# Silu in one table function against tanh and two products, in the gate of a shared feed-forward block

## The chip, the cores and the metric

The kernel runs on one core of a Trainium2 chip. The metric is the device time of one execution in microseconds (us). Every time below is for this one core.

## What is computed

An adaptive-layer-norm block on an input of 2 x 2048 x 256: layer norm and modulation, a Mamba-like selective scan (96 channels, 16 states) with its residual, again layer norm and modulation, and then a feed-forward block with a routed part (8 experts, one each token) and a shared part. The change touches only the shared part:

```python
def _silu(x):
    return jax.nn.silu(x)
...
shared = jax.nn.silu(x @ shared_gate_w) * (x @ shared_up_w) @ shared_down_w
return (shared + routed_sum).reshape(orig_shape)
```

Here `x` has 4096 rows (32 tiles of 128), the gate and up weights are 256 x 512 and the down weight is 512 x 256. silu(x) is x times sigmoid(x), which is the same as 0.5 x (1 + tanh(x/2)).

## The kernel before

Semaphores and the order of the code on each engine set the order of all work; there is no scheduler. The program has a prologue, a **walk** over the sequence in 4 chunks of 512 steps, an **end** part, routing (which token goes to which expert), and a routed part of 39 tiles.

**The walk** has 24 slots a chunk. In each slot one state tile is scanned: DVE multiplies (L1028), DVE scans (L1033, 128x512), POOL multiplies the result (L550), PE sums it (L1385), PE broadcasts for a later slot (L1376) once the scan has left the PSUM bank, and ACT makes the decays `dA` of the next tile with Exp (L715, `decays`).

Beside the scan, the walk does the shared feed-forward of the chunk before, one tile of 128 tokens every three slots. A tile goes through these steps, each in a later slot; the names are those of the slot constants (`IN_T` to `RES`):

- PE transposes the normalised rows (L1429). ACT copies them to bf16 as the high part `hT` (L742), and DVE makes the low part from the same PSUM bank (L1078).
- PE makes the gate product into PSUM bank 4 and the up product into bank 5 (L1435, L1436, L1437 with `hT`), and the router's logits (L1447). DVE copies the logits to `LG` (L1082).
- ACT makes `sg` from the gate (L745, slot constant `TANH`), and DVE makes `av` from `sg`, up and gate (L1088, L1089).
- PE transposes `av` (L1442). ACT copies it as `aT` high (L739), and DVE makes its low part (L1074).
- PE makes the down product (L1435 to L1437 with `aT`), and DVE adds it to `R` (L1092). The down product of one tile waits for the semaphore `lgc` of the next tile, which L1082 sets.

Engines take their instructions strictly in program order. On ACT the order in a slot is: `decays`, then (in some slots) `aT` copy, `hT` copy and `sg`, then (in chunks 1 and 2, every other slot) L769, which cuts an expert weight piece into bf16. So between the `sg` of one tile and the `hT` copy of another there is always one Exp of `decays`.

18 tiles go through `ffn_slot` in the walk (2 in chunk 1, 8 in chunk 2, 8 in chunk 3). The last 14 go through `end_step` after the last scan: `sg` at L792 and `av` at L1165, L1166. The routed part makes its gate with Silu (L826) and one product (L1270).

ACT computes a function from a table set that has to be active. Where the next function isn't in the active set, the build puts an ACT_TABLE_LOAD ahead of the instruction. In this program Exp and Tanh follow one another with no load between them; Exp and Silu do not. Copy and Identity never have a load.

The shared down weight is scaled when it is cut to bf16 (`high_parts` L757 on ACT, `low_parts` L1095 on DVE): by 0.5 before, since `av` holds (tanh + 1) x gate x up.

Of the kernel before, what the change touches and what calls it, by code (L numbers as in the profile page):

```python
# [7 lines left out]
ALU = mybir.AluOpType  # L8
# [81 lines left out]
def flat(ap):  # L90
    return ap.rearrange("p a n -> p (a n)")


def adaln_block(nc, x, lnw, lnb, inW, convw, convb, xW, dtW, dtb, alog, dpar, outW, rW, guW, dnW,
                sgW, suW, sdW, cond, wmod, consts, selc, out):
    ctx = ExitStack()
    with ctx:
# [251 lines left out]
        def gate_bank(q):  # L349

            return 0 if q % 2 else 4
# [264 lines left out]
        def _(act):  # L616
# [116 lines left out]
            def ffn_slot(f, j):  # L733
                q = f * U
                if (u := tile_at(f, j, HID + 1)) is not None and u % U == U - 1:
                    score_tanh((q + u) // U)
                if (u := tile_at(f, j, HID_HI)) is not None:
                    act.wait_ge(S["atp"], q + u + 1)
                    nc.scalar.activation(flat(aT[:, u % 2, 0, :, :]), PS[:, 6, :], ACT.Copy).then_inc(S["atv"], 1)  # L739
                if (u := tile_at(f, j, IN_HI)) is not None:  # L740
                    act.wait_ge(S["ht"], q + u + 1)
                    nc.scalar.activation(flat(hT[:, u % 2, 0, :, :]), PS[:, 6, 0:D], ACT.Copy).then_inc(S["htv"], 1)  # L742
                if (u := tile_at(f, j, TANH)) is not None:
                    act.wait_ge(S["gg"], q + u + 1)
                    nc.scalar.activation(sg[:, u % 2, :], PS[:, 4, :], ACT.Tanh, scale=0.5).then_inc(S["sgs"], 1)  # L745
                if there(f, 0) and j == STATS:
                    root(f, 0, "rv3", "sq3")
                if there(f, 0) and j == STATS + 1:
                    normed(f, "nm3")
                    rows_in(f, 0)  # L750
                    rows_in(f, 1)
                if (u := tile_at(f, j, IN_T - 4)) is not None and not 0 <= u < 2:
                    rows_in(f, u)

            def high_parts(hi, src, n, half):

                nc.scalar.activation(hi, src, ACT.Copy, scale=0.5 if half else 1.0).then_inc(S[n], 1)  # L757
# [16 lines left out]
            act.wait_ge(S["ws"], 16 * (2 * KD + 1))  # L774
            high_parts(WSh[:, 0:KD * 2 * FF], STG[:, 0:KD * 2 * FF], "wsh", False)
            act.wait_ge(S["wsg"], B)
            high_parts(WSh[:, KD * 2 * FF:], flat(STG_gated), "wsh", True)
            lead(pro_slot, 2)
            act.wait_ge(S["wsl"], 2)
            decays(0, 0)  # L780
# [5 lines left out]
            def end_step(s):  # L786
                if (q := FIRST_END + s) < NT:
                    act.wait_ge(S["ht"], q + 1)
                    nc.scalar.activation(flat(hT[:, q % 2, 0, :, :]), PS[:, 2, 0:D], ACT.Copy).then_inc(S["htv"], 1)
                if (q := FIRST_END + s - 1) < NT:  # L790
                    act.wait_ge(S["gg"], q + 1)
                    nc.scalar.activation(sg[:, q % 2, :], PS[:, gate_bank(q), :], ACT.Tanh, scale=0.5).then_inc(S["sgs"], 1)  # L792
                if (q := FIRST_END + s - 2) < NT:
                    act.wait_ge(S["atp"], q + 1)
                    nc.scalar.activation(flat(aT[:, q % 2, 0, :, :]), PS[:, 6, :], ACT.Copy).then_inc(S["atv"], 1)
                    if q % U == U - 1:
                        score_tanh(q // U)
                if s < 3:
                    rows_in(NC - 2, U - 3 + s)
                if s == U // 2 - 1:  # L800
                    root(NC - 1, 0, "rv3", "sq3")
                    normed(NC - 1, "nm3")
                    rows_in(NC - 1, 0)
                    rows_in(NC - 1, 1)
                if U // 2 <= s < U // 2 + U - 2:
                    rows_in(NC - 1, s - U // 2 + 2)
# [29 lines left out]
        def _(v):  # L836
# [231 lines left out]
            def ffn_slot(f, j):  # L1068
                q = f * U
                if (u := tile_at(f, j, HID + 2)) is not None and u % U == U - 1:  # L1070
                    score_end((q + u) // U)
                if (u := tile_at(f, j, HID_HI)) is not None:
                    v.wait_ge(S["atv"], q + u + 1)
                    V.tensor_tensor(flat(aT[:, u % 2, 1, :, :]), PS[:, 6, :], flat(aT[:, u % 2, 0, :, :]),  # L1074
                                    ALU.subtract).then_inc(S["atl"], 1)
                if (u := tile_at(f, j, IN_HI)) is not None:
                    v.wait_ge(S["htv"], q + u + 1)
                    V.tensor_tensor(flat(hT[:, u % 2, 1, :, :]), PS[:, 6, 0:D], flat(hT[:, u % 2, 0, :, :]),  # L1078
                                    ALU.subtract).then_inc(S["htl"], 1)
                if (u := tile_at(f, j, HID)) is not None:  # L1080
                    v.wait_ge(S["rt"], q + u + 1)
                    V.tensor_copy(flat(LG[:, bass.ds(tok(f, u), 1), :]), PS[:, 7, 0:E]).then_inc(S["lgc"], 1)  # L1082
                    if u % U == U - 1:
                        score_max((q + u) // U)
                    p = u % 2
                    v.wait_ge(S["gu"], q + u + 1)
                    v.wait_ge(S["sgs"], q + u + 1)
                    ch.link(V.scalar_tensor_tensor(av[:, p, :], sg[:, p, :], 1.0, PS[:, 5, :], ALU.add, ALU.mult))  # L1088
                    V.tensor_tensor(av[:, p, :], av[:, p, :], PS[:, 4, :], ALU.mult).then_inc(S["a"], 1)  # L1089
                if (u := tile_at(f, j, RES)) is not None:  # L1090
                    v.wait_ge(S["y3"], q + u + 1)
                    V.tensor_tensor(Rt(f, u), Rt(f, u), PS[:, 7, D:2 * D], ALU.add).then_inc(S["r3"], 1)  # L1092
# [31 lines left out]
                                MODB[:, b:b + 1, GB - 3, :].to_broadcast([P, KF, D]), ALU.mult).then_inc(S["wsg"], 1)  # L1124
            v.wait_ge(S["wsh"], 2)
            low_parts(WSl[:, 0:KD * 2 * FF], WSh[:, 0:KD * 2 * FF], STG[:, 0:KD * 2 * FF], "wsl", False)
            low_parts(WSl[:, KD * 2 * FF:], WSh[:, KD * 2 * FF:], flat(STG_gated), "wsl", True)
            v.wait_ge(S["r0"], 1)
            lead(pro_slot, 2)
            v.wait_ge(S["wsl"], 2)  # L1130
# [5 lines left out]
            def end_step(s):  # L1136
                f = NC - 1
                if s == 0:
                    y_out(f, 1)
                if (q := FIRST_END + s) < NT:  # L1140
                    v.wait_ge(S["htv"], q + 1)
                    V.tensor_tensor(flat(hT[:, q % 2, 1, :, :]), PS[:, 2, 0:D], flat(hT[:, q % 2, 0, :, :]),
                                    ALU.subtract).then_inc(S["htl"], 1)
                if s < U // 2:
                    v.wait_ge(S["o"], f * U + 2 * s + 2)
                    for u in (2 * s, 2 * s + 1):
                        V.tensor_tensor(Rt(f, u), Rt(f, u), PS[:, 7, (u % 2) * D:(u % 2 + 1) * D], ALU.add) \
                            .then_inc(S["x1"], 1)
                    v.wait_ge(S["x1"], f * U + 2 * s + 2)
                    for u in (2 * s, 2 * s + 1):  # L1150
                        ch.inc(V.bn_stats(st[:, u, :], Rt(f, u)))
                if s == U // 2 - 1:
                    v.wait_ge(S["n3"], f * U)
                    ch.wait()
                    aggregate(0, "rv3")
                    mean_term(0, f, "sq3", "nm3")
                if (q := FIRST_END + s - 1) < NT:
                    v.wait_ge(S["rt"], q + 1)
                    V.tensor_copy(flat(LG[:, tok(q // U, q % U):tok(q // U, q % U) + 1, :]), PS[:, 3, D:D + E]).then_inc(S["lgc"], 1)
                    if q % U == U - 1:  # L1160
                        score_max(q // U)
                    p = q % 2
                    v.wait_ge(S["gu"], q + 1)
                    v.wait_ge(S["sgs"], q + 1)
                    ch.link(V.scalar_tensor_tensor(av[:, p, :], sg[:, p, :], 1.0, PS[:, gate_bank(q) + 1, :], ALU.add, ALU.mult))  # L1165
                    V.tensor_tensor(av[:, p, :], av[:, p, :], PS[:, gate_bank(q), :], ALU.mult).then_inc(S["a"], 1)  # L1166
                if (q := FIRST_END + s - 2) < NT:
                    v.wait_ge(S["atv"], q + 1)
                    V.tensor_tensor(flat(aT[:, q % 2, 1, :, :]), PS[:, 6, :], flat(aT[:, q % 2, 0, :, :]),  # L1169
                                    ALU.subtract).then_inc(S["atl"], 1)  # L1170
                if s >= 1 and (q := FIRST_END + s - 3) < NT:
                    if q % U == U - 1:
                        score_end(q // U)
                    v.wait_ge(S["y3"], q + 1)
                    V.tensor_tensor(Rt(q // U, q % U), Rt(q // U, q % U), PS[:, 3, 0:D], ALU.add).then_inc(S["r3"], 1)
# [487 lines left out]
```

## Time and profile before

| | us |
|---|---|
| median of 3 runs | 850.12 |
| lowest and highest | 847.92, 852.56 |
| the profiled execution's own time | 852.16 |
| its span in the trace | 850.3 |
| busy PE, DVE, ACT, POOL | 613.4, 618.7, 352.7, 360.3 |
| the walk's slots with feed-forward tiles | about 326 to 548 of the span |
| the end part | about 548 to 624 |

The span is what the trace covers; 1.9 us of the execution's time lie outside it. Engine names: PE is TensorE, DVE is VectorE, ACT is ScalarE, POOL is GpSimd. PS stands for PSUM, WR for a large SBUF buffer that holds many small tensors, the decays and the scan's buffers among them.

### The profile page before, as it was taken

The numbers are of one execution on the slowest core, as the hardware profiler recorded it, in microseconds if no ns is written. First come the engines' busy times: TensorE is split into PE (matmuls) and PEld (weight loads), VectorE is DVE, ScalarE is ACT, GpSimd is POOL, SyncE is SP. The second block draws the span as 40 slices with busy tenths as digits, with TensorE's granted clock in tenths as the row PEclk, the third lists the DMA queues.
The fourth block names the chain that finished last, engine by engine and source line by source line (L and its number), as shares of the span: only waits on it lengthen the run. The fifth ranks groups of instructions, "written<-read, shape, count | busy, mean of one in ns | idle before, by whom it ended". The sixth has DMA issues, their size and how long they took to land.

```text
span 850.3 us, 11070 instructions
## 1 busy us (share of the span) xinstructions
PE 613.4 (72%) x3040; PEld 336.6 (40%) x3040; DVE 618.7 (73%) x1179; ACT 352.7 (41%) x616; POOL 360.3 (42%) x426
## 2 busy tenths in 40 slices
PE   0634666056756876699768988889952999999993
PEld 0232322011212322355334554466631666666662
DVE  5578931899999879877798987776565566666663
ACT  0325734644454563544553433334311444444430
POOL 0006510057767765656565545513103244444421
PEclk9957768567556966989988999999985999999997
DMA  9300002246756553344436223395312132323310
GB/s 293 81 1 1 0 1 73 79 137 197 224 185 179 180 185 115 99 134 130 136 100 191 82 68 102 98 403 211 101 51 69 56 92 85 88 72 88 92 46 8
DMA packets 56860, 96.38 MB, mean 113 GB/s; under 512 B 11448, under 2 KB 28611, under 8 KB 55684
## 3 DMA queue, kind: packets, MB, share of 16 engines
q1 hardware_dynamic: 51812, 81.18, 30.0%
q0 software_dynamic: 4992, 14.51, 5.8%
q8 instruction: 28, 0.46, 0.2%
q14 instruction: 28, 0.23, 0.1%
HBM read 70.16 MB, written 26.41 MB: 114 GB/s over the span
## 4 chain that ended last, share of the span: by engine, by line
PE 35%; DVE 10%; issue 3%; DMA 1%; ACT 1%; DVEq 0%; POOL 0%; POOLq 0%; ACTq 0%
PE PS L1435 9%; PE PS L1436 9%; PE PS L1437 9%; PE PS L1442 3%; DVE WR L1033 3%; PE PS L1429 2%; DVE PS L1028 2%; PE PS L1385 2%; DVE av L1088 1%; DMA out<-yb,idout 1%; PE PS L1376 0%; DMA H<-xs,idin 0%; PE PS L1411 0%; PE PS L1410 0%; DVE WSh L1236 0%
## 5 line engine op out<-in xcount | busy, mean ns | idle before, releaser
L550 POOL TENSOR_TENSOR WR<-WR 128x512 f32<-128x512 f32 x96 | 127.5, 1328 | 160.6 <-DVE WR L1033 160.6
L1033 DVE TENSOR_TENSOR_SCAN WR<-WR,PS 128x512 f32<-128x512 f32 x96 | 122.9, 1280 | 5.8 <-ACT WR L715 1.4
L1385 PE MATMUL PS<-WR,CST 128*128 128x512 f32 x192 | 121.0, 716 | 0.1
L1376 PE MATMUL PS<-WR 96*128 96x512 bf16 x96 | 43.1, 451 | 98.0 <-DVE WR L1033 97.8
L715 ACT ACTIVATE WR<-H,WR 128x512 f32<-128x512 f32 x96 | 68.4, 718 | 66.9 <-DVE WR L1033 61.1
L602 POOL DMA_INDIRECT out<-yb,idout x39 | 39.5, 1012 | 102.9 <-DVE yb L1283 83.8
L1270 DVE TENSOR_TENSOR av<-sg,PS 128x512 f32<-128x512 f32 x39 | 26.8, 688 | 66.2 <-ACT sg L826 66.2
L1376 PEld LDWEIGHTS PS<-WR 96*128 96x128 bf16 x96 | 9.6, 101 | 150.4 <-DVE WR L1033 140.8
L1028 DVE TENSOR_TENSOR PS<-H,PS 128x512 f32<-128x512 f32 x96 | 65.8, 685 | 0.1
L572 POOL TENSOR_TENSOR WR<-WR 128x512 bf16<-128x512 f32 x48 | 53.9, 1123 | 20.8 <-ACT WR L769 20.7
L592 POOL DMA_INDIRECT H<-xs,idin x39 | 38.5, 986 | 56.5 <-DVEq L1249 44.9
L1435 PE MATMUL PS<-WR,hT 128*128 x156 | 59.8, 384 | 0.3 <-issue 0.3
L1436 PE MATMUL PS<-WR,hT 128*128 x156 | 59.7, 382 | 0.0
L1437 PE MATMUL PS<-WR,hT 128*128 x156 | 59.6, 382 | 0.0
L826 ACT ACTIVATE sg<-PS 128x512 f32<-128x512 f32 x39 | 23.3, 597 | 72.5 <-PE PS L1437 72.5
L1436 PE MATMUL PS<-WSl,hT 128*128 128x512 bf16 x128 | 50.5, 394 | 0.0
L1435 PE MATMUL PS<-WSh,hT 128*128 128x512 bf16 x128 | 50.5, 394 | 0.0
L1437 PE MATMUL PS<-WSh,hT 128*128 128x512 bf16 x128 | 50.3, 393 | 0.0
L1385 PEld LDWEIGHTS PS<-WR,CST 128*128 128x128 f32 x192 | 43.6, 230 | 7.9 <-POOL WR L550 1.7
L1442 PE MATMUL PS<-CST,av 128*128 128x128 f32 x284 | 43.6, 276 | 1.1 <-DVE aT L1169 0.7
L1435 PE MATMUL PS<-WSh,aT 128*128 128x256 bf16 x128 | 35.7, 279 | 11.6 <-DVE LG L1082 8.4
L1435 PE MATMUL PS<-WR,aT 128*128 x156 | 42.5, 273 | 1.1 <-DVE yb L1281 1.1
(234 smaller groups left out, 1462.4 us busy)
## 6 DMA issues: line engine op xcount, KB each, us to landing
WR<-crows SPq DMA_DIRECT2D x64, 192.0 KB, 3.4
wsp<-WR SPq DMA_DIRECT2D x48, 256.0 KB, 2.1
WR<-wsp SPq DMA_DIRECT2D x8, 1536.0 KB, 12.9
WR<-in_L_ffn_gate_up_proj SPq DMA_DIRECT2D x32, 256.0 KB, 3.3
WR<-crows SPq DMA_DIRECT2D x64, 128.0 KB, 3.2
xs<-R SPq DMA_DIRECT2D x8, 520.0 KB, 4.3
R<-in_L_attn_feat_patch SPq DMA_DIRECT2D x2, 2048.0 KB, 11.0
WR<-crows SPq DMA_DIRECT2D x64, 64.0 KB, 3.6
```

The source lines that it names most:

```text
L550: nc.gpsimd.tensor_tensor(g[:, i % 2, :], hs[:, i % 2, :], cs[:, k % NCS, :], ALU.mult) \
L572: nc.gpsimd.tensor_tensor(cut[k % 2][:, FF:PW], raw[:, k % 2, :], cut[k % 2][:, 0:FF], ALU.subtract) \
L602: gp.indirect_dma_start(out=of, out_offset=bass.IndirectOffsetOnAxis(ap=idout[:, t:t + 1], axis=0), in_=yb[:, t % 2, :], in_offset=None, b ...
L715: nc.scalar.activation(dA[:, i % 2, :], dl(c, X), ACT.Exp, scale=Apar[:, i:i + 1]) \
L1028: ch.link(V.tensor_tensor(PS[:, i % 2, :], ww(c, X), PS[:, i % 2, :], ALU.mult))
L1033: V.tensor_tensor_scan(hs[:, i % 2, :], dA[:, i % 2, :], PS[:, i % 2, :], state[:, i:i + 1], ALU.mult, ALU.add).then_inc(S["sc"], 1)
L1376: T.matmul(PS[:, i % 2, :], sel[0:SR, i, :], parts(c, SR), start=True, stop=True) \
L1385: T.matmul(PS[:, 3, :], ident, g[:, i % 2, :], start=(i in (0, NA)), stop=(i in (NA - 1, NTILE - 1))).then_inc(S["y"], 1)
L1435: T.matmul(o, lhs[:, 0, k, :], wh(k), start=(k == 0), stop=False)
L1436: T.matmul(o, lhs[:, 0, k, :], wl(k), start=False, stop=False)
L1437: last = T.matmul(o, lhs[:, 1, k, :], wh(k), start=False, stop=(k == n - 1))
L1442: last = T.transpose(PS[:, 6, k * P:(k + 1) * P], av[:, p, k * P:(k + 1) * P], ident)
```

## The change

ACT's function for `sg` becomes Silu with scale 1, in the walk and in the end part. DVE's two products become one, `sg` times up. The down weight is no longer scaled by 0.5; that is the same instruction with another number.

```diff
@@ ffn_slot on ACT
-                    nc.scalar.activation(sg[:, u % 2, :], PS[:, 4, :], ACT.Tanh, scale=0.5).then_inc(S["sgs"], 1)
+                    nc.scalar.activation(sg[:, u % 2, :], PS[:, 4, :], ACT.Silu).then_inc(S["sgs"], 1)
@@ end_step on ACT
-                    nc.scalar.activation(sg[:, q % 2, :], PS[:, gate_bank(q), :], ACT.Tanh, scale=0.5).then_inc(S["sgs"], 1)
+                    nc.scalar.activation(sg[:, q % 2, :], PS[:, gate_bank(q), :], ACT.Silu).then_inc(S["sgs"], 1)
@@ ffn_slot on DVE
-                    ch.link(V.scalar_tensor_tensor(av[:, p, :], sg[:, p, :], 1.0, PS[:, 5, :], ALU.add, ALU.mult))
-                    V.tensor_tensor(av[:, p, :], av[:, p, :], PS[:, 4, :], ALU.mult).then_inc(S["a"], 1)
+                    V.tensor_tensor(av[:, p, :], sg[:, p, :], PS[:, 5, :], ALU.mult).then_inc(S["a"], 1)
@@ end_step on DVE
-                    ch.link(V.scalar_tensor_tensor(av[:, p, :], sg[:, p, :], 1.0, PS[:, gate_bank(q) + 1, :], ALU.add, ALU.mult))
-                    V.tensor_tensor(av[:, p, :], av[:, p, :], PS[:, gate_bank(q), :], ALU.mult).then_inc(S["a"], 1)
+                    V.tensor_tensor(av[:, p, :], sg[:, p, :], PS[:, gate_bank(q) + 1, :], ALU.mult).then_inc(S["a"], 1)
@@ the down weight's high and low parts
-            high_parts(WSh[:, KD * 2 * FF:], flat(STG_gated), "wsh", True)
+            high_parts(WSh[:, KD * 2 * FF:], flat(STG_gated), "wsh", False)
-            low_parts(WSl[:, KD * 2 * FF:], WSh[:, KD * 2 * FF:], flat(STG_gated), "wsl", True)
+            low_parts(WSl[:, KD * 2 * FF:], WSh[:, KD * 2 * FF:], flat(STG_gated), "wsl", False)
```

**ACT in chunk 3, one tile.** These are ACT's instructions from one tile's `aT` copy (L739) to the `hT` copy (L742) of a later tile and on to the next scan slots, before:

```order
L739 ACTIVATE aT<-PS 128x512
L745 ACTIVATE sg<-PS 128x512
L715 ACTIVATE WR<-H,WR 128x512
L742 ACTIVATE hT<-PS 128x256
L715 ACTIVATE WR<-H,WR 128x512
L726 ACTIVATE H<-R,nm,rs 128x256
L715 ACTIVATE WR<-H,WR 128x512
```

The same place of the changed kernel:

```order
L739 ACTIVATE aT<-PS 128x512
L745 ACT_TABLE_LOAD
L745 ACTIVATE sg<-PS 128x512
L715 ACT_TABLE_LOAD
L715 ACTIVATE WR<-H,WR 128x512
L742 ACTIVATE hT<-PS 128x256
L715 ACTIVATE WR<-H,WR 128x512
L726 ACTIVATE H<-R,nm,rs 128x256
L715 ACTIVATE WR<-H,WR 128x512
```

Two loads stand between L739 and L742 that were not there. ACT's whole list has 30 loads before and 62 after. Of the 32, 26 are such pairs (13 tiles), and 6 belong to the five other tiles of the walk, which all had a load or two near this place before. The end part and the routed part together keep their number: one load comes in ahead of the first L792, and the one at L826 goes.

**DVE at the same tile.** DVE's instructions from the low part of `hT` (L1078) on, before:

```order
L1078 TENSOR_TENSOR hT<-PS,hT 128x256
L1082 COPY LG<-PS 128x8
L1088 SCALAR_TENSOR_TENSOR av<-sg,PS 128x512
L1089 TENSOR_TENSOR av<-av,PS 128x512
L1028 TENSOR_TENSOR PS<-H,PS 128x512
L1033 SCALAR_TENSOR_TENSOR WR<-WR,PS 128x512
```

The same place of the changed kernel (its line numbers after L1088 are one lower):

```order
L1078 TENSOR_TENSOR hT<-PS,hT 128x256
L1082 COPY LG<-PS 128x8
L1088 TENSOR_TENSOR av<-sg,PS 128x512
L1028 TENSOR_TENSOR PS<-H,PS 128x512
L1033 SCALAR_TENSOR_TENSOR WR<-WR,PS 128x512
```

One of the two products is gone, and nothing else on DVE has moved. PE, POOL and the DMA queues have the same instructions in the same order.

## Rows read from the trace of the kernel before

**Rows 1.** The page: granted TensorE clock in 40 slices of the span, in tenths.
```profile
PEclk9957768567556966989988999999985999999997
```

**Rows 2.** Groups by line of ACT, whole span (busy us, mean ns, idle before).
```profile
L826 ACT ACTIVATE sg<-PS 128x512 f32<-128x512 f32 x39 | 23.3, 597 | 72.5 <-PE PS L1437 72.5
...
L745 ACT ACTIVATE sg<-PS 128x512 f32<-128x512 f32 x18 | 10.6, 591 | 0.0
L715 ACT ACT_TABLE_LOAD x8 | 10.3, 1283 | 1.9 <-DVE H L1011 0.9 <-DVE WR L1033 0.8
```

**Rows 3.** ACT's timeline at a tile that has a load (start us, us, instruction).
```profile
435.96 0.60 ACT L739 ACTIVATE aT<-PS 128x512 bf16<-128x512 f32 x1 [0.25 <-PE PS L1442]
436.58 1.28 ACT L745 ACT_TABLE_LOAD   x1
437.87 0.60 ACT L745 ACTIVATE sg<-PS 128x512 f32<-128x512 f32 x1
...
438.98 0.37 ACT L742 ACTIVATE hT<-PS 128x256 bf16<-128x256 f32 x1
```

**Rows 4.** Timeline of one three-slot round in chunk 3, 530.3 to 540.2.
```profile
530.29 0.60 ACT L739 ACTIVATE aT<-PS 128x512 bf16<-128x512 f32 x1 [3.85 <-PE PS L1442]
...
530.78 0.59 ACT L745 ACTIVATE sg<-PS 128x512 f32<-128x512 f32 x1
530.92 0.69 DVE L1074 TENSOR_TENSOR aT<-PS,aT 128x512 bf16<-128x512 f32 x1 [3.02 <-ACT aT L739]
531.26 0.72 ACT L715 ACTIVATE WR<-H,WR 128x512 f32<-128x512 f32 x1
...
532.21 0.38 ACT L742 ACTIVATE hT<-PS 128x256 bf16<-128x256 f32 x1 [0.22 <-PE PS L1429]
...
533.45 0.40 DVE L1078 TENSOR_TENSOR hT<-PS,hT 128x256 bf16<-128x256 f32 x1
...
533.83 0.68 DVE L1088 SCALAR_TENSOR_TENSOR av<-sg,PS 128x512 f32<-128x512 f32 x1
534.55 0.69 DVE L1089 TENSOR_TENSOR av<-av,PS 128x512 f32<-128x512 f32 x1
534.67 0.27 PE L1435 MATMUL PS<-WSh,aT 128*128 128x256 bf16 x1
...
535.88 1.28 DVE L1033 TENSOR_TENSOR_SCAN WR<-WR,PS 128x512 f32<-128x512 f32 x1
...
537.22 0.39 PE L1376 MATMUL PS<-WR 96*128 96x512 bf16 x1 [1.07 <-DVE WR L1033]
...
540.23 0.60 ACT L739 ACTIVATE aT<-PS 128x512 bf16<-128x512 f32 x1 [2.23 <-PE PS L1442]
```

**Rows 5.** Waits, 326 to 548 (us in total, times, longest).
```profile
ACT aT L739 <- PE PS L1442: 31.1, 12, 4.3
...
ACT hT L742 <- PE PS L1429: 4.4, 9, 1.3
...
DVE hT L1078 <- ACT hT L742: 2.4, 2, 1.2
```

**Rows 6.** Timeline: the copy L742 and its reader L1078 in other rounds.
```profile
398.36 0.36 ACT L742 ACTIVATE hT<-PS 128x256 bf16<-128x256 f32 x1
...
399.40 0.40 DVE L1078 TENSOR_TENSOR hT<-PS,hT 128x256 bf16<-128x256 f32 x1
...
443.79 0.41 DVE L1078 TENSOR_TENSOR hT<-PS,hT 128x256 bf16<-128x256 f32 x1
...
486.13 0.38 ACT L742 ACTIVATE hT<-PS 128x256 bf16<-128x256 f32 x1 [0.57 <-PE PS L1429]
...
487.02 0.40 DVE L1078 TENSOR_TENSOR hT<-PS,hT 128x256 bf16<-128x256 f32 x1
```

**Rows 7.** Timeline of the end part: DVE's logits copy in the steady rounds, the last products.
```profile
615.97 0.17 DVE L1159 COPY LG<-PS 128x8 f32<-128x8 f32 x1 [1.93 <-PE PS L1447]
...
620.88 0.68 DVE L1165 SCALAR_TENSOR_TENSOR av<-sg,PS 128x512 f32<-128x512 f32 x1
```

## The prediction, made before the changed kernel ran

> **What bounds the kernel now.** I read the page first, for the busy times (of the span of 850.3 us, ACT is busy for 352.7 and DVE for 618.7, as in the table above) and the granted clock [rows 1], then ACT's groups by line, for what a load costs and how often there is one [rows 2], then the timeline of the walk's rounds [rows 3, 4], the waits [rows 5], and the end part [rows 7]. The question for each view is not how busy ACT is, but what waits for it.
>
> In the walk one tile takes a round of three slots. [rows 4] is a plain one, 540.23 - 530.29 = 9.94 us from one `aT` copy to the next. Its chain is: ACT's L739, DVE's run from L1074 at 530.92 to the end of the scan at 535.88 + 1.28 = 537.16 with no gap, PE from L1376 at 537.22 (it had waited 1.07 us for that scan) through the gate product and the transposes, and L739 again at 540.23. So DVE carries 6.2 of 9.9 us, PE 3.0, and ACT 0.6. L1088 and L1089 are both in DVE's run. ACT idles a good deal ahead of L739 (31.1 us in 12 waits [rows 5]), but that idle time lies on the wrong side: after L739 ACT runs L745, the Exp L715 and the copy L742 almost without a gap (0.22 us), and DVE's L1078, in the middle of its run, reads that copy. L742 ends at 532.59 and L1078 starts at 533.45, so the copy has 0.86 us to spare.
>
> **The change part by part.**
>
> *DVE, one product less.* L1088 to L1089 is 534.55 - 533.83 = 0.72 us from start to start. The product that stays is of L1089's kind and shape, 0.69 us. A tile in whose round DVE is on the chain gains 0.72 us.
>
> *ACT, Silu for Tanh.* Silu on the same shape takes 597 ns (L826) against 591 for Tanh (L745) [rows 2]: nothing.
>
> *ACT, the loads.* The load itself is 1.28 us, eight times at L715 alone [rows 2]. It also breaks the overlap of two neighbours: with a load, L745 starts 437.87 - 435.96 = 1.91 us after L739 [rows 3]; without one 530.78 - 530.29 = 0.49 us [rows 4]. So a load costs 1.42 us, and 1.28 us if the lost overlap were free. I take 1.42. A pair costs 2.84.
>
> *What a pair does to a round.* In [rows 4], L742 moves by 2.84 less the 0.22 us that ACT idled ahead of it. L1078 moves by that less what the copy had to spare (0.86, of which some 0.04 is the hand-over, so 0.82): 2.84 - 0.22 - 0.82 = 1.80 us. DVE makes up 0.72. The scan at 535.88, PE's L1376 and all behind it move by 1.08 us. I checked what else waits for ACT there: the Exp at 531.26 feeds the scan at 535.88 and would end near 534.8, in time; `sg` is needed by L1088 at 533.83 or later and would end near 532.8. PE's down product at 534.67 waits for the logits copy behind L1078; it moves by 1 to 1.5 us too, into the gap of 1.07 us ahead of L1376. So the two paths agree here. In chunk 2 PE is tighter and this second path leads, with 0.6 us of slack behind the logits copy; that comes to nearly the same, since 0.6 takes the place of the 0.72 which DVE makes up.
>
> The same subtraction for each of the 18 tiles of the walk (to spare = start of L1078 less end of L742; idle = ACT's ahead of L742):
>
> - 3 plain rounds of chunk 3 (as [rows 4]): +1.08 each, +3.2.
> - 4 rounds in which L769 stands between too, with no idle time and 0.64 us net to spare (398.36 + 0.36 against 399.40 [rows 6]): 2.84 - 0.64 - 0.72 = +1.5 each, +5.9.
> - 4 rounds with a projection or `y_out`: 3 with 0.57 to 0.72 idle and about 0.47 to spare (486.13 + 0.38 against 487.02 [rows 6]), and DVE had 0.27 us of wait for PE behind it: +0.8 each. One has 1.32 idle (the longest of the 9 waits of L742 [rows 5]) and 0.82 to spare: 0. Together +2.3.
> - 2 more rounds of chunk 2 with a full pair, one as in [rows 4] (+1.1), one behind Abs and Exp work on ACT with only 0.3 us to spare (+1.8): +2.9.
> - 2 rounds in which Sqrt follows `sg`, so that the return load was there already and only one is new. L1078 waits 1.2 us for the copy in one of them already [rows 5], so nothing is to spare: 1.42 - 0.72 = +0.7; the other has 0.45 us of idle time before Sqrt: +0.2. Together +0.9.
> - 3 rounds in which the load is hidden, as the one with L742 at 438.98 [rows 3] and L1078 only at 443.79 [rows 6], 4.4 us later: DVE's own work is the chain there, and it gains: -2.1.
>
> Sum over the walk: 3.2 + 5.9 + 2.3 + 2.9 + 0.9 - 2.1 = +13.1 us.
>
> *The end part.* 14 tiles lose a DVE product each, but DVE idles 1.93 us in a steady round before the logits copy [rows 7]: PE is the chain, and there is no gain until the last tile, whose L1165 at 620.88 is on the chain of what ended last. Its `aT` copy would soon be the later one, so -0.5 (-0.72 at most). The load that comes in ahead of the first L792 has about 4 us before DVE needs `sg`, so 0; the load that goes at L826 lay ahead of a wait for PE's products, as L826 has them throughout (72.5 us over its 39 [rows 2]), so 0.
>
> *The down weight* has the same instructions: 0.
>
> Total: +12.6 us, 852.16 + 12.6 = 864.8 against the profiled execution. That execution is 2.0 above the median of 850.12, so against the median I forecast **862.7 us**.
>
> *A rule against the trace.* [rows 3] has nothing of an extra wait: L739 ends at 436.56, the load runs from 436.58 to 437.86, and L745 starts at 437.87. The Trainium skill, "ScalarE: Activation LUTs", section "What ACT_TABLE_LOAD costs", says about 1283 ns for the load, which agrees with the 1283 ns of [rows 2], and another 1380 ns of drain, 2.66 us for every switch, which [rows 3] doesn't show. By it the time would be that of the fourth rival below.
>
> **The rivals.**
>
> 1. *The loads hide and DVE's saving shows: faster.* ACT has idle time, 31.1 us of it ahead of L739 [rows 5]. If the copy L742 had more to spare than it seems, every round would gain 0.72 us: 17 x 0.72 + 0.5 = 12.7 us, 837.4. It decides at an ACT slack (idle plus to spare) of 2.84 - 0.72 = 2.1 us in a round; one round has that, the other twelve with a pair have 0.3 to 1.3. Also for it: nothing but L1078 and the scans reads ACT's late results. 5%.
> 2. *Part of it is given back: no change that can be measured.* The delay of one round could be absorbed in the next where PE and DVE alternate as the chain, for instance in the 3.02 us that L1074 waits in [rows 4]. Against it: that wait ends with L739, which is behind PE, which is behind the delayed scan. If two thirds are absorbed, +4: 854. 8%.
> 3. *The clock falls too.* From 340 to 548 the granted clock is 0.8 to 0.9 or more in every slice, but slices with long waits of PE earlier on show 0.5 and 0.6, near the lower of its two levels (1.2 of 2.4 GHz) [rows 1]. The change adds PE idle time in every round. If the clock in the walk fell from 0.9 to 0.75, PE's 3 us on the chain of each round would grow by a fifth, 0.6 us, in 17 rounds by 10 us: 873. Against: rounds with 1 us waits of PE have kept full matmul speed (0.27 us for L1435 at 534.67 [rows 4]). 12%.
> 4. *A switch costs more than the load's row,* for instance because ACT's pipeline has to empty in a way that a lone load does not show. If each cost 2.66 us, 1.24 more, 28 exposed loads add 34.7: 897. Against: [rows 3]. 5%.
> 5. My forecast with its own bounds: 70%. With 1.28 in place of 1.42 for a load, 28 x 0.14 = 3.9 less, 858.8; with no gain in the three hidden rounds and the end, +2.6, 865.3; and the reading of slack to about 0.2 us a round, 3 us either way: 856 to 868.
>
> **How the numbers follow.** 862.7 is the likeliest. The range reaches up to take in the fallen clock (873) and down to the part that is given back (854): 854 to 873. A difference of 0.5% (4.3 us) is about what a measurement of this kernel can tell from no change. Rival 1 is faster; rival 2 is mostly within 0.5%; forecast, clock and rival 4 are slower, but for a small part of the forecast: 0.05, 0.08, 0.87.
>
> **What would show it.** Right: 62 loads of 1.28 us each; L1078 with waits for L742 in some 14 of 18 rounds, 1 to 2 us each, where it had 2; rounds of 11.0 us where 9.94 stood; down products with waits for L1082; an end part as long as before (about 4.8 us a round) and a routed part unchanged. Wrong: L1078 without waits (rival 1), rounds no longer although L1078 waits (rival 2), gate products over 0.4 us each in many rounds (rival 3), or gaps around the loads (rival 4).

## The result, and the profile after

| kernel | median us | lowest and highest | ratio to before, with its 95% interval |
|---|---|---|---|
| before | 850.12 | 847.92, 853.4 | |
| changed | 859.16 | 858.15, 864.82 | 1.0104 (1.0062 to 1.0145) |

The change costs 9.0 us here, and 14.1 us in a second set of runs that is reported below. The forecast was 862.7, within 854 to 873. The profiled execution of the changed kernel took 864.82 us (span 863.0), 12.7 more than that of before; the sum of the prediction was +12.6 against it.

The page of the changed kernel, its busy times and the granted TensorE clock in 40 slices, which answers to [rows 1]:

```profile
span 863.0 us, 11027 instructions
PE 621.6 (72%) x2997; PEld 339.1 (39%) x3040; DVE 600.4 (70%) x1147; ACT 394.8 (46%) x648; POOL 360.0 (42%) x426
PEclk9966777568557958899779999999985999999997
```

DVE is busy for 18.3 us less than before and ACT for 42.1 more. PE has the same instructions, and is busy for 8.2 us more. The granted clock is lower than before's in two neighbouring slices of the walk, between 410 and 453 us: 7 and 7, where before has 9 and 8. What that means for the comparison comes with the second set of runs. ACT's groups by line in the same trace, which answer to [rows 2]:

```profile
L715 ACT ACT_TABLE_LOAD x24 | 30.8, 1283 | 2.2 <-DVE H L1011 0.9 <-DVE WR L1033 0.8
L826 ACT ACTIVATE sg<-PS 128x512 f32<-128x512 f32 x39 | 23.3, 597 | 74.4 <-PE PS L1435 74.4
L745 ACT ACT_TABLE_LOAD x18 | 23.1, 1283 | 0.3
L745 ACT ACTIVATE sg<-PS 128x512 f32<-128x512 f32 x18 | 10.7, 597 | 0.2
```

Each of the 18 gate functions of the walk has a load ahead of it now, and L715 has 24 where it had 8 [rows 2]. All ACT rows of the trace together hold 63 loads, where before held 31. Silu takes 597 ns, as forecast. Next the waits from 325 to 560 of the changed kernel (us in total, times, longest), for [rows 5]:

```profile
ACT aT L739 <- PE PS L1440: 30.8, 12, 4.9
...
DVE hT L1078 <- ACT hT L742: 24.4, 16, 2.1
...
PE PS L1433 <- DVE LG L1082: 20.5, 15, 3.0
```

DVE's L1078 waited for the copy L742 twice before [rows 5], and waits for it 16 times now. The plain round that answers to [rows 4] is this one (line numbers from L1089 on are one lower, and those in PE's helpers two lower):

```profile
538.23 0.60 ACT L739 ACTIVATE aT<-PS 128x512 bf16<-128x512 f32 x1 [2.23 <-PE PS L1440]
538.85 1.28 ACT L745 ACT_TABLE_LOAD   x1
...
540.14 0.60 ACT L745 ACTIVATE sg<-PS 128x512 f32<-128x512 f32 x1
540.75 1.28 ACT L715 ACT_TABLE_LOAD   x1
542.05 0.72 ACT L715 ACTIVATE WR<-H,WR 128x512 f32<-128x512 f32 x1
542.68 0.36 ACT L742 ACTIVATE hT<-PS 128x256 bf16<-128x256 f32 x1
543.07 0.42 DVE L1078 TENSOR_TENSOR hT<-PS,hT 128x256 bf16<-128x256 f32 x1 [1.60 <-ACT hT L742]
543.49 0.68 DVE L1088 TENSOR_TENSOR av<-sg,PS 128x512 f32<-128x512 f32 x1
543.72 0.27 PE L1433 MATMUL PS<-WSh,aT 128*128 128x256 bf16 x1 [0.94 <-DVE LG L1082]
544.81 1.28 DVE L1033 TENSOR_TENSOR_SCAN WR<-WR,PS 128x512 f32<-128x512 f32 x1
546.14 0.39 PE L1374 MATMUL PS<-WR 96*128 96x512 bf16 x1 [0.96 <-DVE WR L1033]
549.16 0.60 ACT L739 ACTIVATE aT<-PS 128x512 bf16<-128x512 f32 x1 [2.23 <-PE PS L1440]
```

Read it as one chain. ACT runs from 538.23 without a pause to the end of L742 at 543.04, with both loads in it. DVE stands idle for 1.60 us until then. The scan, PE's L1374 and the next L739 follow at the same distances as before. The round is 549.16 - 538.23 = 10.93 us, where 9.94 stood and 11.02 was forecast. L739 still waits 2.23 us for PE: ACT has as much idle time ahead of it as before, and none of it helps.

**Where the 12.7 us of the span are.** L1078 starts 19 times in the walk and so marks off 18 rounds. From the first to the last are 543.39 - 317.04 = 226.35 us before and 554.00 - 312.61 = 241.39 after, so +15.0 (forecast +13.1). The first of them came 4.4 us earlier, though nothing ahead of it was changed. The other 2.1 lie behind the walk (forecast -0.5).

### The profile page after: what moved, and what is told of

Its sections match the earlier page's. It is cut to its first block, busy times and chain, and to the rows that moved or that the text cites. A ratio compares the mean times of both kernels' runs of the same rounds, so it can differ in the third digit from the quotient of the medians.

```text
span 863.0 us, 11027 instructions
## 1 busy us (share of the span) xinstructions
PE 621.6 (72%) x2997; PEld 339.1 (39%) x3040; DVE 600.4 (70%) x1147; ACT 394.8 (46%) x648; POOL 360.0 (42%) x426
## 4 chain that ended last, share of the span: by engine, by line
PE 34%; DVE 7%; ACT 4%; issue 4%; DMA 1%; POOL 1%; DVEq 0%; POOLq 0%; ACTq 0%
PE PS L1434 9%; PE PS L1435 9%; PE PS L1433 8%; PE PS L1440 3%; DVE WR L1033 2%; PE PS L1427 1%; PE PS L1383 1%; ACT L715 1%; ACT L745 1%; DVE PS L1028 1%; DMA out<-yb,idout 1%; ACT WR L715 1%; POOL WR L550 1%; ACT sg L745 1%; DVE av L1088 0%
## 5 line engine op out<-in xcount | busy, mean ns | idle before, releaser
L1383 PE MATMUL PS<-WR,CST 128*128 128x512 f32 x192 | 123.3, 730 | 0.0
L1374 PE MATMUL PS<-WR 96*128 96x512 bf16 x96 | 44.3, 463 | 88.7 <-DVE WR L1033 88.3
L715 ACT ACTIVATE WR<-H,WR 128x512 f32<-128x512 f32 x96 | 68.3, 716 | 44.8 <-DVE WR L1033 41.8
L1374 PEld LDWEIGHTS PS<-WR 96*128 96x128 bf16 x96 | 9.6, 101 | 141.1 <-DVE WR L1033 131.7
L1434 PE MATMUL PS<-WR,hT 128*128 x156 | 59.9, 384 | 1.7 <-issue 0.8
L1435 PE MATMUL PS<-WR,hT 128*128 x156 | 59.9, 384 | 0.0
L826 ACT ACTIVATE sg<-PS 128x512 f32<-128x512 f32 x39 | 23.3, 597 | 74.4 <-PE PS L1435 74.4
L1433 PE MATMUL PS<-WSh,aT 128*128 128x256 bf16 x128 | 35.9, 280 | 23.7 <-DVE LG L1082 20.5
L1433 PE MATMUL PS<-WR,hT 128*128 x137 | 52.7, 385 | 0.0
L1435 PE MATMUL PS<-WSh,hT 128*128 128x512 bf16 x125 | 49.8, 398 | 0.3 <-issue 0.2
L1433 PE MATMUL PS<-WSh,hT 128*128 128x512 bf16 x110 | 44.9, 408 | 0.2 <-issue 0.2
L1433 PE MATMUL PS<-WR,aT 128*128 x156 | 42.5, 273 | 1.2 <-DVE yb L1279 1.2
```

The source lines that it names most:

```text
L715: nc.scalar.activation(dA[:, i % 2, :], dl(c, X), ACT.Exp, scale=Apar[:, i:i + 1]) \
L1374: T.matmul(PS[:, i % 2, :], sel[0:SR, i, :], parts(c, SR), start=True, stop=True) \
L1383: T.matmul(PS[:, 3, :], ident, g[:, i % 2, :], start=(i in (0, NA)), stop=(i in (NA - 1, NTILE - 1))).then_inc(S["y"], 1)
L1433: T.matmul(o, lhs[:, 0, k, :], wh(k), start=(k == 0), stop=False)
L1434: T.matmul(o, lhs[:, 0, k, :], wl(k), start=False, stop=False)
L1435: last = T.matmul(o, lhs[:, 1, k, :], wh(k), start=False, stop=(k == n - 1))
```

## The experiments

Ten kernels ran, each timed beside the kernel before. That kernel's median was 848.67 us beside tanh_one, silu_two, silu_late and silu_chunk3, 848.64 beside silu_early, silu_early_swap, silu_end and filler_one, and 848.86 beside the last two. "Walk" below is the first to the last L1078 (L1086 where the line moved) in the profiled execution, less the 226.35 of before.

| label | gate function, products, order | us | ratio (95%) | walk |
|---|---|---|---|---|
| tanh_one | Tanh, one product | 842.37 | 0.9923 (0.9893 to 0.9953) | -8.0 |
| silu_two | Silu, two | 873.44 | 1.0287 (1.0258 to 1.0316) | +22.0 |
| silu_late | as the change, gate function one slot later | 849.70 | 1.0015 (0.9990 to 1.0040) | -3.4 |
| silu_chunk3 | Silu in 8 of 18 walk tiles | 855.82 | 1.0084 (1.0053 to 1.0116) | +4.0 |
| silu_early | as the change, gate function right behind its slot's Exp | 841.19 | 0.9916 (0.9885 to 0.9948) | -8.0 |
| silu_early_swap | and the `hT` copy ahead of its slot's Exp | 838.04 | 0.9868 (0.9833 to 0.9903) | -9.8 |
| silu_end | Silu in the end part alone | 848.02 | 0.9991 (0.9968 to 1.0014) | +0.1 |
| filler_one | Tanh, one product, two copies for the loads | 851.83 | 1.0046 (1.0023 to 1.0070) | +2.4 |
| tanh_early_swap | Tanh, two, order of silu_early_swap | 844.65 | 0.9956 (0.9935 to 0.9978) | -3.8 |
| changed_again | the changed kernel | 862.99 | 1.0152 (1.0117 to 1.0188) | +10.2 |

The walk column comes from one execution each, and the clock is in it. Before ran at a granted clock of 0.72 in the round from 443.79 to 455.79 and of 0.86 in the one from 520.97 to 533.45. silu_late, silu_early, both swaps and changed_again ran at 1.00 in these two rounds, tanh_one, silu_chunk3 and filler_one only in the second. Each such round is worth about 2 us; that is an estimate, from the 2.65 us by which two executions of the changed kernel differ in the first. So the -3.4 of silu_late, beside an unchanged median, should not be read as a gain of its order.

**One half of the change at a time.** tanh_one is the changed kernel with the old function, so it computes tanh(gate/2) x up and not silu. silu_two is the kernel before with the new function, so it computes (silu + 1) x up x gate.

```diff
# tanh_one, against the changed kernel, at L745 and L792
-ACT.Silu)
+ACT.Tanh, scale=0.5)
# silu_two, against the kernel before, at the same lines
-ACT.Tanh, scale=0.5)
+ACT.Silu)
```

> DVE's saving alone: the changed kernel with Tanh (scale 0.5) put back on ACT, and still one product on DVE, in the walk and in the end part. It computes tanh(gate/2) x up in place of silu(gate) x up; 30 table loads, as before. My theory (DVE's run is on the chain in most rounds, so its saving is real and the loads overpay it): 0.72 us in each of 11 to 17 walk rounds, fewer in the rounds where PE's down product sets the pace, and 0.5 at the end: 838 to 842 us, against 850.1 before. Rival (DVE's product was never on the chain, and the loads cost only what was measured, 9 us): 849 to 851.

> The loads alone: the kernel before with Silu in place of Tanh on ACT, and both products left on DVE. It computes (silu(gate) + 1) x up x gate; 62 table loads. My theory: the changed kernel's time plus what one product saves, 868 to 873 us. Rival (the product is off the chain): as the changed kernel, 858 to 861. Together with the run that has the saving alone it shows whether the two effects add up to the measured +9.

silu_two measured 24.8 us above its kernel before: 32 loads with no saving beside them. The prediction's sum holds 12.7 for the product (18 rounds less one, and the end) and so 25.3 for the loads. The median agrees. Both halves lie 0.4 us above their expected ranges. The rounds agree less well: the walk grew by 22.0, where the same working has 25.3. The waits of silu_two, 300 to 580:

```profile
DVE hT L1078 <- ACT hT L742: 27.8, 17, 2.7
...
PE PS L1435 <- DVE LG L1082: 22.8, 16, 3.5
```

tanh_one gained 6.3 us and not the 12.7 of the first rival, whose price was too high. Its timeline at a round of chunk 2, where PE has the projection too:

```profile
381.09 0.40 DVE L1078 TENSOR_TENSOR hT<-PS,hT 128x256 bf16<-128x256 f32 x1
...
391.28 0.69 DVE L1074 TENSOR_TENSOR aT<-PS,aT 128x512 bf16<-128x512 f32 x1 [1.83 <-ACT aT L739]
...
393.81 0.40 DVE L1078 TENSOR_TENSOR hT<-PS,hT 128x256 bf16<-128x256 f32 x1
```

This round takes 12.72 us, exactly as before (386.68 to 399.40). DVE is done sooner and then waits for PE. Compared round by round, 6 of the 18 gained 0.66 to 0.73 us, two more gained 1.08 and 2.15, and the others between 0.36 and nothing, or lost 0.35. The 2.15 is the round in which before ran at 0.86 and tanh_one at 1.00, so beyond the product's 0.72 it is the clock.

The medians of the two halves would add up to -6.3 + 24.8 = +18.5, and the change measured +9.0 and +14.1. The rounds show one reason. In the round that starts at 466.84 in before, tanh_one gains only 0.04, but with the loads the product is worth 0.7 (+1.70 in silu_two, +0.98 in the changed kernel). A copy that comes late puts DVE on the chain, and then the product counts.

**The same time on ACT without a load.** filler_one is tanh_one with a copy of 128x1024 ahead of and behind each gate function of the walk, into a buffer that is not yet in use.

```diff
+                    fill(2 * (q + u))
                     nc.scalar.activation(sg[:, u % 2, :], PS[:, 4, :], ACT.Tanh, scale=0.5).then_inc(S["sgs"], 1)
+                    fill(2 * (q + u) + 1)
```

> Plain ACT work in place of the loads: the run with the saving alone (Tanh and one product, which computes tanh(gate/2) x up), with a copy of 1024 elements to an unused buffer ahead of the gate function and one behind it in each of the 18 walk tiles, and no load more than before. I expect 1.1 to 1.2 us a copy, a pair 2.3 against the loads' 2.84. My theory (a load costs by the time it takes in ACT's order and by nothing else): 852 to 857 us, 10 to 15 above 842.4. Rival (a load stalls more than ACT's own order, and plain work would hide): 842 to 848.

Here is its group by line, and ACT's and DVE's part of a round (start, us):

```profile
L736 ACT ACTIVATE yb<-one 128x1024 bf16<-128x1024 f32 x36 | 37.9, 1052 | 0.5 <-PE PS L1443 0.5
```

```profile
528.23 1.05 ACT L736 ACTIVATE yb<-one 128x1024 bf16<-128x1024 f32 x1
529.17 0.59 ACT L752 ACTIVATE sg<-PS 128x512 f32<-128x512 f32 x1
529.65 1.05 ACT L736 ACTIVATE yb<-one 128x1024 bf16<-128x1024 f32 x1
530.60 0.72 ACT L715 ACTIVATE WR<-H,WR 128x512 f32<-128x512 f32 x1
531.21 0.38 ACT L748 ACTIVATE hT<-PS 128x256 bf16<-128x256 f32 x1
```

A filler takes 529.17 - 528.23 = 0.94 us from start to start, so a pair moves the copy by 1.9 us, where a pair of loads moves it by 2.84. The fillers cost 851.83 - 842.37 = 9.5 us, and the loads on the same kernel 859.16 - 842.37 = 16.8 (or 20.6 with changed_again). filler_one came out just below its expected 852 to 857, since a pair took 1.9 us and not 2.3. Two thirds of the time on ACT, about half of the cost: that fits a delay of which the first part is covered by the time to spare. The last plain round of chunk 3 shows it in numbers. Against tanh_one the fillers cost 0.77 us there, where 1.88 - 0.22 - 0.82 = 0.84 is left over, and the loads cost 1.72, where 2.84 - 0.22 - 0.82 = 1.80 is. So nothing beyond the time that a load takes up in ACT's order is needed to explain its price.

**The loads stay, their place moves.** In silu_late the gate function runs one slot later, so that it and its loads come behind the `hT` copy:

```diff
-IN_T, IN_HI, GATE, UP, TANH, HID, HID_T, HID_HI, DOWN, RES = 0, 1, 2, 3, 3, 4, 5, 6, 7, 8
+IN_T, IN_HI, GATE, UP, TANH, HID, HID_T, HID_HI, DOWN, RES = 0, 1, 2, 3, 4, 4, 5, 6, 7, 8
```

> The changed kernel with ACT's gate function one slot later (TANH = 4), so that ACT's order is aT copy, Exp of the decays, hT copy, load, Silu, load, Exp. The same computation, the same 62 loads and one product. My theory (the loads cost because they stand between the aT copy and the hT copy that L1078 waits for): L1078 has its copy in time again; sg comes about 0.6 us after DVE would take it, which uses up the 0.72 that DVE saves: 849 to 851 us. Rival A (loads cost wherever they stand, by ACT's time or a stall of the engine): 858 to 861. Rival B (the late Exp makes a scan wait): over 855, with waits of L1033 for L715.

```profile
531.62 0.60 ACT L739 ACTIVATE aT<-PS 128x512 bf16<-128x512 f32 x1 [2.23 <-PE PS L1440]
532.11 0.71 ACT L715 ACTIVATE WR<-H,WR 128x512 f32<-128x512 f32 x1
533.53 0.38 ACT L742 ACTIVATE hT<-PS 128x256 bf16<-128x256 f32 x1 [0.70 <-PE PS L1427]
533.93 1.28 ACT L745 ACT_TABLE_LOAD   x1
534.77 0.40 DVE L1078 TENSOR_TENSOR hT<-PS,hT 128x256 bf16<-128x256 f32 x1
535.23 0.60 ACT L745 ACTIVATE sg<-PS 128x512 f32<-128x512 f32 x1
...
535.92 0.69 DVE L1088 TENSOR_TENSOR av<-sg,PS 128x512 f32<-128x512 f32 x1 [0.68 <-ACT sg L745]
```

In this timeline the copy waits only for PE, and L1078 no longer waits. The wait has gone to L1088, which needs `sg`: 15 times, 1.5 us at most. No scan waits for its Exp, and the kernel is where it was before, with the same 63 loads: both rivals are out. My reading, that this place is cheaper because the load's time is set against one product's start alone, was not tested by itself.

silu_early and silu_early_swap take the gate function out of the feed-forward's step and put it right behind the Exp of the same slot, ahead of the prologue's copies and of the `aT` copy. The swap also puts the `hT` copy ahead of the Exp of its own slot. The edit of silu_early_swap, shortened:

```diff
 def slot(c, n, j):
+    high_slot(c - 1, j)     # the hT copy; in silu_early it stands behind pro_slot
     if scanned(c):
         scan_tile(c, n, j)
+    gate_slot(c - 1, j)     # the gate function
     if n is not None:
         pro_slot(c, n, j)
     ffn_slot(c - 1, j)
```

> The changed kernel with ACT's gate function moved the other way: in its slot it stands right behind the Exp of the decays, ahead of the prologue's copies and of the aT copy. The same computation, 62 loads, one product. My theory: the load ahead of Silu falls into ACT's wait for PE ahead of the aT copy (some 2.2 us in a round), and of the return load's 1.42 us only 0 to 0.8 is left over after what the hT copy has to spare, while DVE keeps its 0.72: 842 to 847 us, faster than before by 0.2 to 0.8%. Rival A (loads cost wherever they stand): 858 to 861. Rival B (Silu's wait for the gate product now holds up the aT copy): 849 or more, with waits of L1074 longer than before.

> As the one with the gate function early, and the hT copy also ahead of the Exp of the decays in its slot, so that no load stands between the aT copy and the hT copy. My theory: L1078 waits no more than before, and the whole of DVE's saving shows: 841 to 844 us, as the run with the saving alone (842.4). Rival (the Exp comes too late for its scan, as it now waits behind PE's transposes and a load): 846 or more, with waits of L1033 for L715.

silu_early ran in 841.19 us, 0.8 below the expected range. From 325 to 560 its `hT` copy is waited for 6 times, 3.1 us in all, where the changed kernel has 16 waits and 24.4 us; in silu_early_swap there is no such wait in that stretch. The timeline of silu_early_swap, one plain round of chunk 3:

```profile
522.28 0.73 ACT L715 ACTIVATE WR<-H,WR 128x512 f32<-128x512 f32 x1 [0.82 <-DVE WR L1041]
523.02 1.28 ACT L737 ACT_TABLE_LOAD   x1
524.80 0.60 ACT L737 ACTIVATE sg<-PS 128x512 f32<-128x512 f32 x1 [0.49 <-PE PS L1443]
525.29 0.59 ACT L751 ACTIVATE aT<-PS 128x512 bf16<-128x512 f32 x1
527.20 0.38 ACT L743 ACTIVATE hT<-PS 128x256 bf16<-128x256 f32 x1 [1.31 <-PE PS L1435]
527.60 1.28 ACT L715 ACT_TABLE_LOAD   x1
528.44 0.40 DVE L1086 TENSOR_TENSOR hT<-PS,hT 128x256 bf16<-128x256 f32 x1
528.90 0.72 ACT L715 ACTIVATE WR<-H,WR 128x512 f32<-128x512 f32 x1
530.15 1.28 DVE L1041 TENSOR_TENSOR_SCAN WR<-WR,PS 128x512 f32<-128x512 f32 x1
```

Both loads are there. The first runs in the time in which ACT would wait for PE's gate product anyway (it still waits 0.49 us behind the load). The second runs behind the copy, and its Exp ends at 529.62, half a microsecond before the scan that reads it. The round is 9.26 us (519.18 to 528.44), 0.68 less than 9.94. At 838.04 us this is the fastest kernel of the study, faster than before and than tanh_one: the saving shows in spite of the 32 loads. It came out 3 us faster than I had expected.

**The order without the change.** tanh_early_swap has that order with the old function and both products.

> The order alone: the kernel before (Tanh, two products) with ACT's order of the fastest version, the gate function right behind the Exp of the decays and the hT copy ahead of it. The same computation as before, 30 loads. The fastest version ran in 838.0 against 848.6. Theory A (its gain is DVE's saved product, and the order only hides the loads): 847 to 850 us, as before. Theory B (the earlier hT copy is itself worth something, as it feeds the logits copy that PE's down product waits for, and that explains why it beats the run with the saving alone, 842.4, by 4 us): 843 to 846.

The order alone is worth 4.2 us on its own kernel before (848.86), so theory A is out. Two of the rounds that gained are the two in which before's L1078 already waited for the copy [rows 5]. The round that ends at 413.25 gained 1.32 us. The other ends at 360.15, where the copy stood behind an Abs (L675) in ACT's order; first before, then tanh_early_swap:

```profile
360.15 0.42 DVE L1078 TENSOR_TENSOR hT<-PS,hT 128x256 bf16<-128x256 f32 x1 [1.14 <-ACT hT L742]
```

```profile
354.19 0.41 DVE L1086 TENSOR_TENSOR hT<-PS,hT 128x256 bf16<-128x256 f32 x1
```

The wait is gone and the round is 1.22 us shorter. In three more rounds, which gained 1.78, 1.22 and 1.58, the clock differs: before ran there at 0.78, 0.72 and 0.86, and tanh_early_swap at 1.00. Two rounds lost 1.07 and 1.44.

The kernel of silu_early_swap is 6.6 us below this one, as tanh_one was 6.3 us below the kernel before. So on this order the loads are free to within the error of the measurement, if the product is worth here what it was worth there. No kernel with this order, one product and no added loads was run, so that is argued and not shown.

**Where in the program.** silu_chunk3 has Silu in the 8 tiles of the last chunk alone; silu_end has it in the end part alone. Both keep the halved down weight and multiply Silu's result by 2 in the same single product.

```diff
# silu_chunk3, walk, DVE; ACT chooses Silu or Tanh by the same condition; LATE = 10
+                    if q + u >= LATE:
+                        V.scalar_tensor_tensor(av[:, p, :], sg[:, p, :], 2.0, PS[:, 5, :], ALU.mult, ALU.mult).then_inc(S["a"], 1)
# silu_end, end part, DVE
+                    V.scalar_tensor_tensor(av[:, p, :], sg[:, p, :], 2.0, PS[:, gate_bank(q) + 1, :], ALU.mult, ALU.mult).then_inc(S["a"], 1)
```

> Part of the change: Silu and one product (sg x 2 x up, in one instruction) only in the 8 tiles of the walk's last chunk; the first 10 tiles and the end part keep Tanh and two products. The same result is computed. 45 table loads. My theory by the rounds of chunk 3 in the forecast, +0.8 x 3, +1.1 x 3, +0.2 and 0: +5 to +6, so 855 to 856 us; the traces of before and after, tile by tile, gave +3.5 to +5. Rival (the cost comes mostly from chunk 2, where PE is tighter and ACT also cuts weights): under +2, 850 to 852.

> Silu only in the end part's 14 tiles, where DVE makes the product in one instruction (sg x 2 x up); the walk is as before. The same result, 30 table loads. My theory: PE sets the pace of the end part, and only the last tile's product counts: 848 to 850 us against 848.7, nothing that can be measured, with 0.5 us less from the last logits copy of the end part to the first instruction of the routing in the trace. Rival (the end part's products are on the chain too): 0.72 in each of 14 tiles, 839.

Both came out as expected. The end part alone is within its interval of nothing. Its timeline shows the small gain, in the time from the last logits copy to the routing's first sum; first silu_end, then the kernel before:

```profile
620.55 0.17 DVE L1159 COPY LG<-PS 128x8 f32<-128x8 f32 x1 [2.35 <-PE PS L1446]
...
627.07 0.42 DVE L1188 TENSOR_REDUCE yb<-LG 128x32 f32<-128x256 f32 x1
```

```profile
620.55 0.17 DVE L1159 COPY LG<-PS 128x8 f32<-128x8 f32 x1 [2.16 <-PE PS L1447]
...
627.59 0.42 DVE L1189 TENSOR_REDUCE yb<-LG 128x32 f32<-128x256 f32 x1
```

It is 7.04 - 6.52 = 0.52 us; the forecast had -0.5.

**The changed kernel once more.** The walk of the changed kernel was +15.0, more than the +13.1 that I had summed, and one round was 4.6 us longer. A second set of runs was to show whether that belongs to the change.

> The changed kernel itself once more, beside the last variant on one chip, to have its distance from the kernel before in more runs. It was 859.16 against 850.12, ratio 1.010 (1.006 to 1.0145). I expect a ratio of 1.010 to 1.014, since its walk in the trace grew by 15 us and the run with Silu and two products, which is the same less one product, was 24.8 above. Rival: under 1.008, then part of the growth in the trace belongs to that one execution's clock.

The time came out a little above the expected, 862.99 against 848.86, which is 14.1 us. Its walk, though, was +10.2, and 16 of its 18 rounds agree with those of the first trace within 0.6 us. The two others differ by 2.74 and 2.65 us. One of them lies at 417 to 430; these are the rows of that stretch (busy us of PE, PEld, DVE, ACT and POOL with their instructions, then the granted clock) for before, the changed kernel, and changed_again:

```profile
417.00:430.00 13.00, 9.76 (x49) 4.78 (x49) 9.72 (x16) 7.69 (x15) 7.00 (x9) 1.00 0.68 202
```

```profile
417.00:430.00 13.00, 11.39 (x35) 5.02 (x37) 7.08 (x9) 6.36 (x9) 5.50 (x7) 0.63 0.45 122
```

```profile
417.00:430.00 13.00, 10.47 (x55) 4.97 (x54) 8.44 (x12) 8.61 (x14) 6.24 (x9) 0.97 0.40 121
```

In the first execution PE ran near its lower level (0.63 of full speed), in the second at 0.97. The kernel before has its own such stretches elsewhere, one of them here:

```profile
526.00:530.00 4.00, 4.00 (x13) 1.90 (x12) 1.86 (x3) 0.44 (x1) 2.47 (x4) 0.60 0.18 65
```

There both executions of the changed kernel ran at 1.00, and were 0.64 us faster in that round, where a plain round is 0.99 slower. So the clock of before hides 1.6 us of the change's cost in both.

The other round that differs answers to before's 443.79 to 455.79. Before ran there at 0.72, the first execution at 0.76 and changed_again at 1.00. The first one's +2.09 compares like with like, and the -0.56 of changed_again does not. With like clock against like, the first walk comes to 15.0 - 2.7 + 1.6 = 13.9 us and the second to 10.2 + 2.65 + 1.6 = 14.4. Both are estimates, near the forecast's 13.1.

## Why the prediction was right, and where a step was off

- **A load costs 1.42 us of ACT's order, with no further wait: held.** L739 at 538.23 ends at 538.83, the load starts at 538.85, and L745 at 540.14, 1.91 us after L739 as in [rows 3]. The fourth rival (897) is out by this and by silu_two, whose +24.8 is the 25.3 of 1.42 a load. The Trainium skill, "ScalarE: Activation LUTs", section "What ACT_TABLE_LOAD costs", adds 1380 ns of drain to each load; this trace agrees with its 1283 ns for the load and shows no drain.
- **The subtraction for each kind of round: mostly held.** Taken from changed_again, whose rounds held less slow clock than the first execution's, against the forecast: plain rounds +0.99 and +1.50 (1.08; the second was +0.96 in the first execution; a third, -0.64, is the one of before's slow clock), a plain one of chunk 2 +0.99 (1.1), rounds with L769 +1.73, +1.14 and +1.62 (1.5; the fourth, -0.56, holds a slow stretch of before, and was +2.09 where both were slow), projections +0.99, +0.70, +0.51 (0.8), the round with `y_out` -0.12 (0), Sqrt rounds +0.83 and +0.10 (0.7 and 0.2), the one behind Abs and Exp +1.83 (1.8).
- **Three hidden rounds that gain 0.7: one of three missed.** They came to -0.01, -0.70 and -0.72. In the first, tanh_one shows only -0.28 as well: the product was not on that round's chain.
- **The saving on its own was oversized.** The working let the 0.72 us of the product and the 0.6 us of slack behind the logits copy stand for one another, which was right for the sum with loads. The first rival's price took 0.72 in every round, 12.7 us; tanh_one shows 6.3. In rounds that PE sets, the product was not on the chain. The first rival's condition was right all the same: silu_early_swap gives ACT the room, and the time falls below that of before, 4.2 us of it by the order itself.
- **Given back in the next round (second rival): not seen.** Neighbouring rounds add up as their own subtractions say.
- **The clock (third rival): not as a trend.** The granted clock over the span was 0.846 to 0.856 in the changed kernel's first set of runs, and 0.852 in the profiled execution of before. But stretches of slow clock fell in other places, and one of them made the largest single term of the measured difference (+4.57 in one round, which was +1.83 in changed_again). The prediction read 0.8 to 0.9 or more in every slice of the walk behind 340, and slices of 21 us hid two slow rounds of before, at 0.72 and 0.86. It gave no term to this, in either direction.
- **The end part: the gain held, the length did not.** The last tile gave 7.04 - 6.53 = 0.51 us. But the two rounds behind the Sqrt were together 1.7 us longer in the changed kernel's profile (10.44 and 5.25 against 9.22 and 4.79), with L1433 at 0.42 and 0.63 us, where before it had 0.27 and 0.38 behind the same wait of 2.53 us. silu_end has the same change of the end part and does not have this, and changed_again, the same kernel, has 9.22 and 4.80, so the 1.7 belongs to the execution and not to the change: the granted clock over the two rounds was 0.89, and 1.00 in before. From the routing's first sum to the end the changed kernel took 1.4 us more (1.1 in changed_again), where the forecast had nothing. tanh_one, whose instructions there are those of before, took 1.0 more as well and silu_two 0.2 less, so these runs can't show that as a term of the change.
- **The median** is 3.5 us below the forecast, while the profiled execution met its sum. The two sets of runs of the changed kernel have medians of 859.16 and 862.99, so this is about the kernel's own spread, and the second set is within 0.3 of the 862.7. That is closer than the method deserves. The agreement of 12.7 with 12.6 is partly luck too: +15.0 for +13.1 in the walk was balanced by an earlier start of it (-4.4), and the +15.0 holds 2.7 us of its own slow clock.

What stays open: how much of the 4.2 us of the order alone is the two waits that it removes (1.22 and 1.32 us) and how much the clock. Over all executions the granted clock was 0.859 on average in tanh_early_swap and 0.8545 in the kernel before beside it, and no run tells whether the order brings that about.

## What to carry to other kernels

Price an extra instruction on a half idle engine by what stands behind it in that engine's order: subtract the idle time and the time to spare of the next result that another engine reads, and only the rest counts. Thirty-two added table loads cost nothing that could be measured in one order and 17 to 21 us in another, so look for a place in front of a wait that is there anyway before giving up a cheaper formula. A product that is taken off an engine is worth its time only in the rounds which that engine sets; count those rounds, not the instructions.

## What I had not expected of the hardware

- Two executions of the changed kernel had stretches of TensorE near half of its full clock in different places (0.63 against 0.97 from 417 to 430), worth 2.7 us of a round each. They do not always move: silu_end, whose walk is that of before, ran at 0.72 and 0.86 in the same two rounds, and every round of its walk is within 0.13 us of before's. A profile of two kernels that differ by 1% can't be subtracted round by round without looking at the clock first.
- Two neighbouring activations overlap: a copy of 1.05 us holds up the next by 0.94, a Tanh of 0.59 by 0.48. A load breaks this on both sides (0.02 us from L739's end to the load, 0.01 from the load's end to L745).
- A Tanh that follows Silu in the end part (L731, the routing's scores) has no load ahead of it, while an Exp that follows Silu always has one. So in this program Tanh needs no load behind either.
